# Layernorm passes moved from VectorE to ScalarE, and the final loop's tile order rotated, in a Mamba block with FFN on eight cores

**Profiler page.** The page is one execution under the profiler, slowest core; times in us unless marked ns, Lnnn a source line. Parts: engine busy times, 40 slices in busy tenths (PEclk is TensorE's granted clock), DMA queues, the critical chain, the costliest instruction groups (busy, mean ns, idle before and its releaser), DMA issues.

```text
span 4690.0 us, 21555 instructions; the slowest of 8 cores (4670.5 to 4690.0 us)
## 1 busy us (share of the span) xinstructions
PE 1718.8 (37%) x3396; PEld 350.1 (7%) x3461; DVE 2962.5 (63%) x3227; ACT 1085.7 (23%) x1550; POOL 186.4 (4%) x345
## 2 busy tenths in 40 slices
PE   2775763000101333333367521001224222045455
PEld 0121110000000000000011100000000000011010
DVE  3221017888888777777710388888888888674333
ACT  2121024222222222222200332222232232110000
POOL 0111000000000000000000000001001000000000
PEclk9897555555555555555555555555555555555555
DMA  2665000000000111111110011001001000210000
GB/s 59 114 118 99 0 2 16 14 14 25 20 11 11 27 27 27 27 27 27 27 59 0 12 20 27 14 18 27 14 16 32 16 9 18 85 63 27 18 26 19
DMA packets 70421, 142.42 MB, mean 30 GB/s; under 512 B 10030, under 2 KB 10158, under 8 KB 70166
## 3 DMA queue, kind: packets, MB, share of 16 engines
q0 software_dynamic: 33968, 63.23, 8.2%
q1 hardware_dynamic: 36326, 77.82, 4.9%
HBM read 151.80 MB, written 37.75 MB: 40 GB/s over the span
## 4 chain that ended last, share of the span: by engine, by line
DVE 54%; PE 21%; issue 11%; DMA 6%; ACT 5%; DVEq 1%; SPq 1%; POOL 0%; ACTq 0%; POOLq 0%
DVE big_b L747 12%; DVE big_b L733 12%; DVE big_b L755 6%; DVE sm L726 6%; DMA sm<-d_sz 3%; DVE bigf L783 2%; PE psA L606 2%; PE psE L606 2%; PE psB L440 2%; PE psA L440 2%; PE psB L606 2%; PE psE L440 2%; DVE big_b L769 2%; DVE big_b L774 2%; PE psA L994 2%
## 5 line engine op out<-in xcount | busy, mean ns | idle before, releaser
L720 ACT ACTIVATE bigf<-bigf,pa 128x1024 f32<-128x1024 f32 x512 | 584.5, 1148 | 1634.8 <-DVE big_b L747 802.7
L733 DVE TENSOR_TENSOR_SCAN big_b<-bigf,sm 128x1024 bf16<-128x1024 f32 x256 | 586.6, 2292 | 146.6 <-ACT bigf L720 106.5
L747 DVE TENSOR_TENSOR_SCAN big_b<-bigf,hcol,sm 128x1024 bf16<-128x1024 f32 x256 | 601.8, 2351 | 64.5 <-DVE sm L726 42.2
L697 DVE TENSOR_TENSOR bigf<-bigf 128x512 f32<-128x512 f32 x64 | 41.4, 686 | 539.3 <-ACT bigf L691 539.3
L755 DVE TENSOR_TENSOR big_b<-big_b,big_a 128x1024 bf16<-128x1024 bf16 x512 | 351.9, 687 | 27.9 <-DVE big_b L747 1.6
L726 DVE TENSOR_TENSOR sm<-sm,big_a 128x1024 bf16<-128x1024 bf16 x512 | 350.9, 685 | 1.9 <-ACT big_a L559 0.2
L440 PE MATMUL psB<-arena,big_b 128*128 128x512 bf16 x335 | 168.1, 502 | 229.7 <-ACT bigf L680 106.5
L440 PE MATMUL psA<-arena,big_b 128*128 128x512 bf16 x329 | 162.5, 494 | 231.4 <-ACT bigf L680 158.0
L440 PE MATMUL psE<-arena,big_b 128*128 128x512 bf16 x336 | 168.3, 501 | 167.9 <-ACT bigf L680 106.5
L410 PE MATMUL psT<-big_b 128*128 128x128 bf16 x32 | 8.5, 266 | 599.3 <-DVE big_b L403 590.9
L666 PE MATMUL psE<-arena,big_b 128*128 128x512 bf16 x166 | 97.6, 588 | 341.9 <-ACT bigf L680 318.9
(11 more groups left out here) (178 smaller groups left out, 2480.5 us busy)
## 6 DMA issues: line engine op xcount, KB each, us to landing
big_b<-w_in POOLq DMA_DIRECT2D x64, 256.0 KB, 4.2
sm<-ffn_w POOLq DMA_DIRECT2D x64, 256.0 KB, 5.9
convh<-x SPq DMA_DIRECT2D x16, 512.0 KB, 3.5
big_b<-w_dt POOLq DMA_DIRECT2D x32, 256.0 KB, 4.2
sm<-d_xconv SPq DMA_DIRECT2D x32, 256.0 KB, 3.4
sm<-d_sz SPq DMA_DIRECT2D x32, 256.0 KB, 4.1
d_yg<-big_b SPq DMA_DIRECT2D x32, 256.0 KB, 2.5
bigf<-x SPq DMA_DIRECT2D x16, 512.0 KB, 4.3
```

The lines of the kernel that those rows point to most:

```text
L720: return e.activation(bigf[:, T1 + sp * 1024:T1 + (sp + 1) * 1024], bigf[:, DTB:DTB + 1024], AF.Exp, scale=pa[:, it * 16 + s:it * 16 + s + 1])
L733: return e.tensor_tensor_scan(big_b[:, HLn:HLn + 1024], bigf[:, T1 + sp * 1024:T1 + (sp + 1) * 1024], sm[:, 6144:7168], 0.0, ALU.mult, ALU ...
L747: return e.tensor_tensor_scan(big_b[:, HLn:HLn + 1024], bigf[:, T1 + sp * 1024:T1 + (sp + 1) * 1024], sm[:, 6144:7168], hcol[:, ic:ic + 1] ...
```

**Old kernel.**

- time, median of 2 runs: 4694.87 us (4693.64 to 4696.1)
- the profiled execution, its own time: 4691.67 us
- its span, slowest core (all cores 4670.5 to 4690.0): 4690.0 us
- PE busy: 1718.8 us (37%)
- DVE (VectorE) busy: 2962.5 us (63%)
- ACT (ScalarE) busy: 1085.7 us (23%)
- POOL busy: 186.4 us (4%)

**Reference program.**

```python
def _layernorm(x, eps=1e-5):                 # no scale, no shift
    m = jnp.mean(x, axis=-1, keepdims=True)
    v = jnp.var(x, axis=-1, keepdims=True)
    return (x - m) / jnp.sqrt(v + eps)

def attn(inputs):                            # per sequence, L = 2048
    x, z = jnp.split(inputs @ W_in, 2, axis=-1)           # 1024 -> 2 x 2048
    x = silu(causal_depthwise_conv4(x, conv_w) + conv_b)
    dt_in, Bm, Cm = jnp.split(x @ W_x, [1024, 1040], axis=-1)
    dt = softplus(dt_in @ W_dt + b_dt)
    y = selective_scan(x, dt, -exp(A_log), Bm, Cm, D=1)   # 16 states
    return (y * silu(z)) @ W_out                          # 2048 -> 1024

def ffn(x):                                  # one of eight matrices is chosen
    idx = argmax(log_softmax(logits) - log(-log(u)))
    return x @ W[idx] + b[idx]

x = x + _layernorm(attn(_layernorm(x)))
x = x + _layernorm(ffn(_layernorm(x)))
```

**Change tried.** In `emit_p1_lt` and in `ln_ops` the two sums come from two ScalarE activations with an accumulated output (Copy, then Square), and the normalising pass is a ScalarE Identity with scale and bias; one more one-column VectorE operation computes the bias, minus mean times reciprocal deviation. In the final loop the order of the calls is rotated. The columns of `statn` used by the second and third layernorm move from 8 and 16 to 10 and 20.

```diff
@@ emit_p1_lt
-            kb.op("vector", lambda e: e.reduce_sum(statn[:, sb0:sb0 + 1], convh[:, 0:1024],
-                                                   axis=AX.X), r=[XT], w=[("statn", sb0, sb0 + 1)])
-            kb.op("vector", lambda e: e.tensor_mul(convh[:, 1024:2048], convh[:, 0:1024],
-                                                   convh[:, 0:1024]), r=[XT], w=[SQ])
-            kb.op("vector", lambda e: e.reduce_sum(statn[:, sb0 + 1:sb0 + 2], convh[:, 1024:2048],
-                                                   axis=AX.X), r=[SQ], w=[("statn", sb0 + 1, sb0 + 2)])
+            kb.op("scalar", lambda e: e.activation(convh[:, 1024:2048], convh[:, 0:1024],
+                                                   AF.Copy,
+                                                   accum_out=statn[:, sb0:sb0 + 1]),
+                  r=[XT], w=[SQ, ("statn", sb0, sb0 + 1)])
+            kb.op("scalar", lambda e: e.activation(convh[:, 1024:2048], convh[:, 0:1024],
+                                                   AF.Square,
+                                                   accum_out=statn[:, sb0 + 1:sb0 + 2]),
+                  r=[XT], w=[SQ, ("statn", sb0 + 1, sb0 + 2)])
...
             def f_norm(e, stg_ap=stg_ap):
-                return e.tensor_scalar(stg_ap, convh[:, 0:1024],
-                                       statn[:, sb0 + 2:sb0 + 3], statn[:, sb0 + 7:sb0 + 8],
-                                       ALU.subtract, ALU.mult)
-            kb.op("vector", f_norm, r=[XT, ("statn", sb0 + 2, sb0 + 8)], w=[STG])
+                return e.activation(stg_ap, convh[:, 0:1024], AF.Identity,
+                                    bias=statn[:, sb0 + 8:sb0 + 9],
+                                    scale=statn[:, sb0 + 7:sb0 + 8])
+            kb.op("scalar", f_norm, r=[XT, ("statn", sb0 + 7, sb0 + 9)], w=[STG])
@@ ln_ops, called three times for each token tile of the final stage
-            kb.op("vector", lambda e: e.reduce_sum(s_[:, sb_:sb_ + 1],
+            kb.op("scalar", lambda e: e.activation(bigf[:, sq_lo:sq_lo + 1024],
                                                    bigf[:, src_lo:src_lo + 1024],
-                                                   axis=AX.X), r=[SRC], w=[c(0, 1)])
-            kb.op("vector", lambda e: e.tensor_mul(bigf[:, sq_lo:sq_lo + 1024],
+                                                   AF.Copy,
+                                                   accum_out=s_[:, sb_:sb_ + 1]),
+                  r=[SRC], w=[SQ5, c(0, 1)])
+            kb.op("scalar", lambda e: e.activation(bigf[:, sq_lo:sq_lo + 1024],
                                                    bigf[:, src_lo:src_lo + 1024],
-                                                   bigf[:, src_lo:src_lo + 1024]),
-                  r=[SRC], w=[SQ5])
-            kb.op("vector", lambda e: e.reduce_sum(s_[:, sb_ + 1:sb_ + 2],
-                                                   bigf[:, sq_lo:sq_lo + 1024],
-                                                   axis=AX.X), r=[SQ5], w=[c(1, 2)])
+                                                   AF.Square,
+                                                   accum_out=s_[:, sb_ + 1:sb_ + 2]),
+                  r=[SRC], w=[SQ5, c(1, 2)])
...
-            kb.op("vector", dst_fn, r=[SRC, c(2, 8)] + list(extra_r), w=[dst_w])
+            kb.op("vector", lambda e: e.tensor_scalar(s_[:, sb_ + 8:sb_ + 9],
+                                                      s_[:, sb_ + 2:sb_ + 3],
+                                                      s_[:, sb_ + 7:sb_ + 8], -1.0,
+                                                      ALU.mult, ALU.mult),
+                  r=[c(2, 3), c(7, 8)], w=[c(8, 9)])
+            def f_dst(e):
+                return e.activation(dst_ap_fn(), bigf[:, src_lo:src_lo + 1024],
+                                    AF.Identity, bias=s_[:, sb_ + 8:sb_ + 9],
+                                    scale=s_[:, sb_ + 7:sb_ + 8])
+            kb.op("scalar", f_dst, r=[SRC, c(7, 9)], w=[dst_w])
@@ the final loop
         emit_tail_a(0)
         for lt in range(NT):
-            if lt + 1 < NT:
-                emit_tail_a(lt + 1)
             emit_tail_b(lt)
             if lt + 2 < NT:
                 emit_mix(lt + 2)
+            if lt + 1 < NT:
+                emit_tail_a(lt + 1)
```

More of the change, by code:

```diff
@@ L397, in emit_p1_lt @@
                   r=[("statn", sb0 + 6, sb0 + 7)], w=[("statn", sb0 + 7, sb0 + 8)])
+            kb.op("vector", lambda e: e.tensor_scalar(statn[:, sb0 + 8:sb0 + 9],
+                                                      statn[:, sb0 + 2:sb0 + 3],
+                                                      statn[:, sb0 + 7:sb0 + 8], -1.0,
+                                                      ALU.mult, ALU.mult),
+                  r=[("statn", sb0 + 2, sb0 + 3), ("statn", sb0 + 7, sb0 + 8)],
+                  w=[("statn", sb0 + 8, sb0 + 9)])
             if h == 0:
@@ L936, in build_nc, with ln_ops @@
         statn = sb("statn", [128, 128], F32)
-        def ln_ops(src_lo, dst_fn, dst_w, sb_, extra_r=(), sq_lo=None):
+        def ln_ops(src_lo, dst_ap_fn, dst_w, sb_, sq_lo):
             SRC = ("bigf", src_lo, src_lo + 1024)
-            if sq_lo is None:
-                sq_lo = T1
             SQ5 = ("bigf", sq_lo, sq_lo + 1024)
@@ L1020, in emit_tail_a @@
             sb0 = (lt % 4) * 32
[L1021 to L1026, removed]
+            ln_ops(mb, lambda sqs=sqs: bigf[:, sqs:sqs + 1024],
                    ("bigf", sqs, sqs + 1024), sb0, sq_lo=sqs)
@@ L1033, in emit_tail_a @@
             X2 = ("bigf", x2s, x2s + 1024)
[L1034 to L1040, removed]
+            ln_ops(x2s, lambda l2s=l2s: big_b[:, l2s:l2s + 1024],
+                   ("big_b", l2s, l2s + 1024), sb0 + 10, sq_lo=sqs)
             for dt_ in range(8):
@@ L1093, in emit_tail_b @@
                       w=[("bigf", xs + n2 * 512, xs + n2 * 512 + 512)])
[L1094 to L1100, removed]
+            ln_ops(xs, lambda sqs=sqs: bigf[:, sqs:sqs + 1024],
+                   ("bigf", sqs, sqs + 1024), sb0 + 20, sq_lo=sqs)
             kb.op("vector", lambda e, sqs=sqs, x2s=x2s: e.tensor_add(
```

**Forecast.** The prediction took VectorE to pace final-stage tiles without a TensorE mix and a serial loop those with one. Lost overlap +74, mix tiles -11 and early layernorms -15 sum to +48 us: 4,743 us, range 4,712 to 4,775.

**Outcome.** Slower: a run takes 1.4% more time than it did.

The changed kernel takes 4757.45 us (median of 7 runs, 4750.67 to 4761.04) against 4693.77 us for the kernel before (6 runs): ratio 1.0135, 95% interval 1.0123 to 1.0147. That is 64 us slower. The forecast was 4,743 us, range 4,712 to 4,775.

What follows compares the result with a forecast made beforehand.

Steps and rivals of the forecast that it cites:

- The two regimes: Final stage before the change: VectorE paces 23.9 us per tile without a TensorE mix; with one, a serial 51.7 us loop.
- Moved passes: Each layernorm: three VectorE passes of 1.22 us become two ScalarE passes of about 1.15 us; net about 0.7 us less.
- The early gain: First stage: its sixteen layernorms give back about 1 us each, 15 us.
- The feared microsecond per accumulating pass: Some 45 exposed layernorms: accumulating ScalarE passes cost about 1 us more each, giving about 4,830 us; chance of slower 0.15.
- Mix steps: Final stage, eight tiles with a mix: loop stays serial behind ScalarE's evictions, about 50.3 us each, 11 us saved.
- The rival that the mix hides the layernorms: Final stage: mix runs beneath layernorms, 13 us on each of eight tiles, about 4,640 us; chance of faster 0.03.
- The term that was mis-sized: Final stage without a mix: overlap lost, 33.6 us per tile, 261 us where before 187 us, 74 us lost.
- the likeliest verdict: Whole kernel: time within 2% of the kernel before, chance 0.82.

**Why the prediction was right, and where it was off.**

**Main cause.** The kernel got slower because the rotated order puts the end of one token tile and the start of the next in series wherever there is no mix (product with W_out) on TensorE to fill the time. The end of tile lt (bias, third layernorm) needs its FFN, and the next tile's two layernorms now stand behind it in the in-order streams of VectorE and ScalarE. Before, they stood ahead of it and ran during the FFN. A step is the time from one token tile's x addition to the next tile's. Seven steps have no mix; they went from 158.5 us to 250.3 us, 92 us more. With the rotation alone, layernorms still on VectorE, the kernel took 4759.8 us; with the layernorms on ScalarE alone it took 4679.62 us (before: 4693.55 us beside these runs). With the old order put back for the first six steps alone, the changed kernel fell from 4757.45 to 4687.87 us.

**The two regimes.** The prediction split the final stage into steps of 23.9 us without a mix, paced by VectorE, and a serial loop of 51.7 us with one. That split held, and a busy share of 63% on VectorE told neither. It was not exact: of each 23.9 us VectorE was idle for 1.99 us, until a y store had landed. The change took 259 us off VectorE, and moving the layernorms alone gained 14 us. In the final stage, where most of those passes lay, they stayed in the same serial chain on another engine: with the old order the time from tile 0's x addition to tile 15's was 573 us with them on ScalarE and 572 us with them on VectorE.

**Moved passes.** The prediction took 1.15 us for each ScalarE pass, 0.7 us gained per layernorm in the chain, and 15 us gained on the sixteen early layernorms. Measured: Copy and Square take 1.06 us and a read of the accumulator of 0.19 us follows each, 1.24 us from start to start; the normalising pass takes 1.24 us. A step with a mix has two layernorms in it and got 1.2 us shorter, 0.6 us for each. The early gain is of the size forecast, but no single figure of it is firm: tile 0's x addition came 16.1 us earlier on the slowest core of the changed kernel and 15.2 us earlier with the layernorms alone moved. Over the eight cores its mean was 4073.7 and 4078.6 us in two kernels with the early layernorms on VectorE, and 4058.5 to 4067.6 us in five with them on ScalarE: 6 to 20 us, about 13 on average. The feared microsecond per accumulating pass did not exist. The Trainium skill, page "ScalarE: Activation LUTs", section "What ACT_TABLE_LOAD costs", gives 186 ns + 0.833 ns per element with immediate scale and bias and about 93 ns more for each pointer operand: 1039 ns and 1225 ns for 1024 elements, an estimate by that page. The trace agrees within 2%, with 1057 ns and 1242 ns; the accumulator read is a further instruction of 188 ns.

**Mix steps.** The prediction gave 50.3 us for each of the eight steps with a mix, 11 us saved, because ScalarE's two evictions stand ahead of the next tile's layernorms and wait for the mix; measured were 50.5 us and 9.9 us. With the evictions put behind those layernorms, on the same engine, a mix step took 38.2 us and the kernel 4667.32 us. The Trainium skill, page "PSUM — Partial Sum Buffer", section "Engine vs sequencer instructions", says that the queues of ScalarE, VectorE and GpSimd are strictly first in, first out; the 12 us per step agree. The rival that the mix hides the layernorms was wrong for the changed kernel and right in part for the order: with the sums left on VectorE they did run under the mix, and a mix step took 47.2 us.

**The two halves do not add.** The order alone cost 66 us, the layernorms alone gained 14 us, and both together cost 64 us, not 52. In the rotated order the move to ScalarE takes the sums of the next tile's first layernorm out of the mix's shadow: the eight mix steps go from 377.9 to 404.0 us, 26 us given back. That eats what the move gains in the rotated order, 10 us in the seven steps without a mix and the 6 to 20 us of the early stage.

**The term that was mis-sized.** For a step without a mix the prediction added 13.9 us of transposes and FFN matmuls, 12.2 of two layernorms, 6.8 of eviction and third layernorm and 0.7 for the x load behind the y store: 33.6 us, and 74 us lost in all. Measured: 35.8 us on average and 92 us. Four of the seven steps are 34.0 to 34.2 us, so the sum was right to 0.6 us there; three are 37.7 to 38.4 us. In those a term was left out: ScalarE is idle for 4.46 us until the y store issued just before has landed (2.9 us of it from issue to landing), although its pass writes the other parity's buffer. All y stores count on one semaphore, and a wait for the store two tiles back is placed after the newer store joined its group, so it waits for both. With one semaphore for each parity all six steps took 33.8 to 34.0 us, 12.9 us less in sum, and the kernel 4742.69 us. So this wait is 13 of the 18 us by which the loss was forecast too small; most of the rest is half a microsecond in each of seven steps. That the kernel without the wait lands within 1 us of the forecast of 4,743 us is in part luck, because smaller errors cancel. The Trainium skill, page "DMA: Bandwidth & Descriptors", section "Why a DMA increments its semaphore by 16 and not by 1", asks for one semaphore per slot in flight for the sake of stale data. No run here shows stale data; what the shared semaphore cost here is time.

**The range** of 4,712 to 4,775 us held 4757.45 us, and the likeliest verdict, within 2%, came true; so did the direction.

**What to carry to other kernels.**

Before rotating a software pipeline, write down for each engine what stands ahead of the next tile's first operation and what that waits for; a rotation that helps the steps with filler work can put the steps without it in series. An operation moved to another engine also takes that engine's place in the order: here the evictions in front of the layernorms cost 12 us in each of eight steps (50.5 against 38.2 us), and the shorter passes gained 1.2 us in each. Where stores of alternating buffers share one counter, a wait for the older may be a wait for the newer; look for steps that alternate between two lengths. Before crediting a stage with a few microseconds, see how far the marker that ends it scatters: here tile 0's x addition lay up to 20 us apart on the eight cores of one execution, and up to 5 us apart in the mean of two kernels with the same code ahead of it.

**What was not expected of the hardware.**

- In the rotated order with VectorE layernorms, 4.5 us of each mix step (51.7 to 47.2 us) were hidden though the same chain passes through ScalarE: only its two one-column operations (0.30 and 0.20 us) were held back by the eviction, and the sums were ready.
- An accumulating ScalarE pass shows as two instructions, 1057 ns and 188 ns; Copy, Square and Identity ran between Ln and Exp with no table load in the final stage's rows.
- A y store of 512 KB took 2.9 us from issue to landing in the chain (4203.40 to 4206.31), and an x load issued behind it about 4.0 us (4.15 us in the step at 4169.83). With the semaphores split the x load is what ends last before the x addition in every step without a mix.
